# Three pieces for each feed-forward half, small steps between groups of blocks, and scatters straight from SBUF

## What was changed

- Each feed-forward half runs in three pieces, of one, two and one batch (128, 192 and 128 blocks), each with its own z_sorted and e_out. Routing and scattering go by single batches (a "unit", u = 0 to 7).
- Routing (R), attention (A) and combining (C) become small steps, and most are placed between the quads of the block loops. GpSimd's order follows from it.
- The normalised rows stay in SBUF (zs, two buffers of a batch) and are scattered from there; z_rows is gone. The first fill of z_sorted with zeros is 128 + 192 + 128 blocks.
- To make room, eo holds two quads where it held two octs and is stored a quad at a time; wdn has two buffers where it had three; gat is a ring of three granules of 4 gathers. Attention works on half a batch of transposed tokens. Side steps share banks S0 and S1.
- The loads of rows are issued from ScalarE's queue, and ScalarE evicts both halves of the transposed rows (VectorE did one of them).

```diff
+PIECES = [(f, part) for f in range(2) for part in ((0,), (1, 2), (3,))]
+UNITS = 2 * B
+BLKS = [len(part) * TILES * TOPK + E for _, part in PIECES]
+QUADS = [n // QB for n in BLKS]
+OCTS = [n // OB for n in BLKS]
+QUAD0 = [sum(QUADS[:p]) for p in range(len(PIECES))]
+OCT0 = [sum(OCTS[:p]) for p in range(len(PIECES))]
...
+GRAN = 4
+RING = 3
...
+def route_steps(u):
+    p, i = piece_of(u)
+    yield "ln_f", u
     for s in range(PAIRS + 3):
+        if s < PAIRS or s >= 3:
+            yield "rt1", u, s
+        if 1 <= s < PAIRS + 2:
+            yield "rt2", u, s
+    yield "top", u
+    yield "rank", u
+    if i == len(PIECES[p][1]) - 1:
+        for k in range(i + 1):
+            yield "slots", p, k
+        yield "table", p
+    for s in range(3):
+        yield "wts", u, s
+def combine_steps(u):
+    for j in range(TILES):
+        for h in range(TOPK // GRAN):
+            yield "tile", u, j, h
+def block_steps(p, *placed):
+    due = sorted((a + (z - a) * (i + 1) / (len(steps) + 1), k, i, step)
+                 for k, (a, z, steps) in enumerate(placed) for i, step in enumerate(steps))
+    yield "begin", p
+    for q in range(QUADS[p]):
+        yield "quad", p, q
+        while due and due[0][0] < q + 1:
+            yield due.pop(0)[3]
+    yield "end", p
+    for _, _, _, step in due:
+        yield step
...
 def schedule():
...
+    R = [list(route_steps(u)) for u in range(UNITS)]
+    A = [list(attend_steps(b)) for b in range(B)]
+    C = [list(combine_steps(u)) for u in range(UNITS)]
+    yield from R[0]
+    yield from R[1]
+    yield "scale", 0
+    yield "scale", 1
+    yield from R[2]
+    yield from block_steps(0, (0, 24, R[3]))
+    yield from block_steps(1, (16, 33, C[0]), (34, 48, A[0]))
+    yield from block_steps(2, (0, 15, R[4]), (2, 18, C[1]), (18, 32, A[1]), (18, 32, C[2]))
+    yield from R[5]
+    yield from A[2]
+    yield from block_steps(3, (0, 12, R[6]), (0, 16, C[3]), (16, 32, A[3]))
+    yield from R[7]
+    yield from block_steps(4, (24, 42, C[4]))
+    yield from block_steps(5, (0, 17, C[5]), (17, 32, C[6]))
+    yield from C[7]
+POOL_ORDER = "S0 S1 S2 S3 C0 C1 C2 S4 C3 S5 S6 S7 C4 C5 C6 C7".split()
...
-        wdn = sb("wdn", [P, 3, 2, D])
+        wdn = sb("wdn", [P, 2, 2, D])
...
-        eo = sb("eo", [P, 2, OB, D])
-        gat = sb("gat", [P, HT_TILES, D])
-        zr = sb("zr", [P, 2, 2, D])
+        eo = sb("eo", [P, 2, QB, D])
+        zs = sb("zs", [P, 2, TILES, D])
+        gat = sb("gat", [P, RING, GRAN, D])
+        zra = sb("zra", [P, 2, D])
...
                 if g >= 2:
+                    sp.wait_ge(eb_full, g - 1)
                 for j in range(QB):
+                    sp.dma_start(wdn[(j % 2) * I:(j % 2 + 1) * I, g % 2, j // 2, :],
+                                 w_dn[bass.ds(e[j], 1)].rearrange("o i c -> (o i) c")).then_inc(wdn_in[g % 2], GOLD)
...
+            def store_quad(p, q):
+                g = QUAD0[p] + q
+                sp.wait_ge(ea_used, g + 1)
+                sp.wait_ge(eb_used, g + 1)
+                o, j = q // 2, QB * (q % 2)
+                dst = e_out[PIECES[p][1]][o * OB * P:(o + 1) * OB * P, :].rearrange("(p j) c -> p j c", j=OB)
+                sp.dma_start(dst[:, j:j + QB, :], eo[:, g % 2, :, :]).then_inc(eo_out[g % 2], GOLD)
...
+            sp.wait_ge(zero_set, 1)
+            for i in range(1, len(parts)):
+                for k in range(fills(i)):
+                    fill(sp, i, k)
...
+                    if q >= 2:
+                        store_quad(p, q - 2)
...
+                part = PIECES[p][1]
+                if u < B:
+                    pool.wait_ge(zero_out[p], fills(p) * GOLD)
+                pool.wait_ge(idx_done, u + 1)
+                pool.wait_ge(z_done[0], (u + 1) * PAIRS)
+                for j in range(TILES):
                     for k in range(TOPK):
-                        pool.indirect_dma_start(z_sorted[n % 2], bass.IndirectOffsetOnAxis(idx[:, n % 2, j, k:k + 1], 0),
-                                                gat[:, j, :], None, bounds_check=SLOTS - 1,
-                                                oob_is_err=False).then_inc(scattered[j], GOLD)
...
+                        pool.indirect_dma_start(z_sorted[part], bass.IndirectOffsetOnAxis(idx[:, u % B, j, k:k + 1], 0),
+                                                zs[:, u % 2, j, :], None, bounds_check=BLKS[p] * P - 1,
+                                                oob_is_err=False).then_inc(scattered[u % 2], GOLD)
+            def gather(u):
+                p, i = piece_of(u)
+                part = PIECES[p][1]
+                last = QUAD0[p] + QUADS[p]
+                for k in range(2):
+                    pool.wait_ge(eo_out[k], GOLD * last // 2)
+                for j in range(TILES):
+                    for h in range(TOPK // GRAN):
+                        g = granule(u, j, h)
+                        if g < RING:
+                            for k in range(len(parts)):
+                                pool.wait_ge(zero_out[k], fills(k) * GOLD)
+                        else:
+                            pool.wait_ge(combined, g - RING + 1)
+                        for k in range(GRAN):
+                            at = h * GRAN + k
+                            pool.indirect_dma_start(gat[:, g % RING, k, :], None, e_out[part],
+                                                    bass.IndirectOffsetOnAxis(idx[:, u % B, j, at:at + 1], 0),
+                                                    bounds_check=BLKS[p] * P - 1,
+                                                    oob_is_err=False).then_inc(gathered[g % RING], GOLD)
...
+            for name in POOL_ORDER:
+                (scatter if name[0] == "S" else gather)(int(name[1]))
...
+            def load_rows(p, o):
+                g = OCT0[p] + o
+                if o == 0:
+                    for u in units_of(p):
+                        act.wait_ge(scattered[u % 2], TILES * TOPK * GOLD * (u // 2 + 1))
+                if g >= 2:
+                    act.wait_ge(zb_full, 2 * (g - 1))
+                nc.scalar.dma_start(rows[:, g % 2, :, :],
+                                    z_sorted[PIECES[p][1]][o * OB * P:(o + 1) * OB * P, :].rearrange("(p j) c -> p j c", j=OB)
+                                    ).then_inc(rows_in[g % 2], GOLD)
...
-                act.wait_ge(za_full, g + 1)
                 if g:
                     act.wait_ge(gu_full, g)
-                nc.scalar.activation(zT[:, 0:2, :, :].rearrange("p j k t -> p (j k t)"), bank[ZA][:],
-                                     ACT.Copy).then_inc(za_used, 1)
+                for k, done, free in ((0, za_full, za_used), (1, zb_full, zb_used)):
+                    act.wait_ge(done, g + 1)
+                    nc.scalar.activation(zT[:, 2 * k:2 * k + 2, :, :].rearrange("p j k t -> p (j k t)"),
+                                         bank[(ZA, ZB)[k]][:], ACT.Copy).then_inc(free, 1)
             def evict_e(g):
                 act.wait_ge(ea_full, g + 1)
-                if g >= 4:
-                    act.wait_ge(eo_out[g // 2 % 2], GOLD * (g // 4))
-                else:
-                    act.wait_ge(zero_out[1], ZPARTS * GOLD)
-                b = QB * (g % 2)
-                nc.scalar.activation(eo[:, g // 2 % 2, b:b + QB - 1:2, :], bank[EA][:].rearrange("p (j c) -> p j c", j=2),
+                if g >= 2:
+                    act.wait_ge(eo_out[g % 2], GOLD * (g // 2))
+                nc.scalar.activation(eo[:, g % 2, 0:QB - 1:2, :], bank[EA][:].rearrange("p (j c) -> p j c", j=2),
                                      ACT.Copy).then_inc(ea_used, 1)
...
-            def evict_z(g):
-                dve.wait_ge(zb_full, g + 1)
-                if g:
-                    dve.wait_ge(gu_full, g)
-                nc.vector.tensor_copy(zT[:, 2:4, :, :].rearrange("p j k t -> p (j k t)"), bank[ZB][:]).then_inc(zb_used, 1)
...
+            def combine(u, j, h):
+                g = granule(u, j, h)
+                t = (u % B) * TILES + j
+                dve.wait_ge(gathered[g % RING], GRAN * GOLD * (g // RING + 1))
+                if g:
+                    dve.wait_ge(combined, g)
```

More of the change, by code:

```diff
@@ L35, with piece_of, units_of @@
 GOLD = 16
+GRAN = 4
+RING = 3
 RW = E + 1 + 2 * I
 MAGIC = float(0x5F3759DF)
-ZCOPY = 2 * OB * D
-ZPARTS = BLK * D // ZCOPY
+ZCOPY = RING * GRAN * D
 WPARTS = 8
-assert BLK % OB == 0 and BIG > SLOTS
+assert all(n % OB == 0 for n in BLKS) and BIG > SLOTS
 S0, S1, ZA, ZB, GU, HT, EA, EB = range(8)
+def piece_of(u):
+    f, b = u // B, u % B
+    p = next(i for i, (g, part) in enumerate(PIECES) if g == f and b in part)
+    return p, PIECES[p][1].index(b)
+def units_of(p):
+    f, part = PIECES[p]
+    return [f * B + b for b in part]
 def attend_steps(b):
     yield "ln_a", b
[L48 to L53, removed]
     for c in range(2):
+        for i in range(2):
+            yield "za", b, c, i
+            yield "za_out", b, c, i
         for m in range(KC):
@@ L89, in spread @@
```

(138 more changed lines are left out.)

562 lines of the change are left out of this document (207 added, 355 removed).

## The program it belongs to

```python
# x: (4, 1024, 256); layernorm over the last axis, eps 1e-5
x = x + 0.5 * ffn(layernorm(x))
x = x + attn(layernorm(x))
x = x + 0.5 * ffn(layernorm(x))        # the same weights

def attn(x):                           # linear recurrence, no softmax
    r, k, v = sigmoid(x @ Wr.T), x @ Wk.T, x @ Wv.T
    scale = exp(pos[:, None] * log(sigmoid(decay))[None, :])
    state = cumsum(k * v / clip(scale, 1e-10), axis=1) * scale
    out = r * state                    # (B, 1024, 256)
    normed = (out - mean) * rsqrt(var + 1e-5) * gn_weight + gn_bias   # mean, var of a whole batch
    return normed @ Wo.T

def ffn(h):                            # 64 experts, 64 wide, the top 8 of each token
    shared = sigmoid(h @ gate.T) * ((silu(h @ sg.T) * (h @ su.T)) @ sd.T)
    top_vals, top_idx = top_k(softmax(h @ router.T), 8); top_vals /= sum(top_vals)
    return shared + sum over the 8 experts e of top_vals[e] * ((silu(h @ g_e.T) * (h @ u_e.T)) @ d_e.T)
```

## Where the time went without the edit

| what | value |
|---|---|
| time, median of 3 | 1921.11 us (1916.76 to 1926.54) |
| the profiled execution's own time, its span | 1940.49 us, 1938.2 us |
| mean granted TensorE clock | 0.813 of full speed |
| busy: PE, DVE, ACT, POOL | 1165.6, 1018.1, 454.8, 1052.3 us |
| matmul instructions of the 192 quads: L994, L1015, L979, L1003 | 3072, 1536, 1536, 384 |
| gathers L487, scatters L472, of 128 KB each | 512 (1040 ns each), 512 (995 ns each) |
| DMA traffic | 484.17 MB, mean 250 GB/s |

### One profiled run, no edit

How to read it: one execution, slowest core, us unless ns; L and a number is a source line. 1 busy time by engine, 2 the same in 40 slices (tenths; PEclk the granted TensorE clock), 3 DMA queues, 4 the chain that set the end, 5 groups by cost and what they waited for, 6 DMA issues and landing times.

```text
span 1938.2 us, 28376 instructions
## 1 busy us (share of the span) xinstructions
PE 1165.6 (60%) x7656; PEld 931.4 (48%) x7656; DVE 1018.1 (53%) x2659; ACT 454.8 (23%) x889; POOL 1052.3 (54%) x1041
## 2 busy tenths in 40 slices
PE   0423326899977878744654585488997777781000
PEld 0312215777766767513342344377786666670000
DVE  1355362444447675476866765644443766542333
ACT  0322202233322222303031223133332222220000
POOL 2037777773047760175744776577503676305776
PEclk9765567999989999876876787699998999896555
DMA  9596978999889998643432444499987999783333
GB/s 394 226 349 250 382 286 275 367 383 344 267 260 337 332 312 271 205 131 97 139 111 84 147 142 149 171 358 374 365 278 253 321 337 338 240 279 122 111 106 97
DMA packets 175094, 484.17 MB, mean 250 GB/s; under 512 B 34464, under 2 KB 108640, under 8 KB 146144
## 3 DMA queue, kind: packets, MB, share of 16 engines
q1 hardware_dynamic: 124064, 322.91, 48.7%
q0 software_dynamic: 50880, 159.45, 23.9%
HBM read 249.44 MB, written 232.78 MB: 249 GB/s over the span
## 4 chain that ended last, share of the span: by engine, by line
PE 17%; issue 13%; DVE 12%; DMA 8%; POOL 7%; SPq 3%; ACT 2%; POOLq 0%; DVEq 0%; ACTq 0%
POOL gat L487 7%; DMA rows<-z_sorted 5%; DVE X L686 4%; PE bank L994 4%; PE bank L1015 3%; PE bank L1038 3%; PE bank L979 2%; SPq L347 2%; PE bank L1057 1%; DMA e_out<-eo 1%; PE bank L1088 1%; DVE bn L706 1%; DMA gat<-e_out,idx 1%; DMA wdn<-in_w_dn_dram 1%; PE bank L1074 0%
## 5 line engine op out<-in xcount | busy, mean ns | idle before, releaser
L487 POOL DMA_INDIRECT gat<-e_out,idx x512 | 532.7, 1040 | 557.2 <-issue 422.0
L472 POOL DMA_INDIRECT z_sorted<-gat,idx x512 | 509.4, 995 | 319.7 <-DVE idx L858 164.5
L994 PE MATMUL bank<-wgu,zT 128*128 x3072 | 415.6, 291 | 22.5 <-issue 17.8
L994 PEld LDWEIGHTS bank<-wgu,zT 128*128 128x128 f32 x3072 | 377.9, 201 | 89.7 <-issue 89.7
L686 DVE SCALAR_TENSOR_TENSOR X<-gat,w,X 128x256 f32<-128x256 f32 x512 | 249.5, 487 | 168.3 <-DMA gat<-e_out,idx 152.1
L1015 PE MATMUL bank<-wdn,hT 64*128 64x256 f32 x1536 | 223.1, 410 | 91.0 <-DVE hT L662 85.5
L979 PE MATMUL bank<-ident,rows 128*128 128x128 f32 x1536 | 210.3, 282 | 93.9 <-DMA rows<-z_sorted 75.7
L979 PEld LDWEIGHTS bank<-ident,rows 128*128 128x128 f32 x1536 | 180.1, 146 | 104.5 <-DMA rows<-z_sorted 55.7
L1015 PEld LDWEIGHTS bank<-wdn,hT 64*128 64x128 f32 x1536 | 136.2, 190 | 135.8 <-DVE hT L662 96.3
L679 DVE COPY eo<-bank 128x512 f32<-128x512 f32 x192 | 132.8, 692 | 130.2 <-PE bank L1015 74.8
L662 DVE COPY hT<-bank 128x256 f32<-128x256 f32 x192 | 81.1, 423 | 221.7 <-PE bank L1003 215.7
(11 more groups left out here) (143 smaller groups left out, 961.0 us busy)
## 6 DMA issues: line engine op xcount, KB each, us to landing
rows<-z_sorted SPq DMA_DIRECT2D x96, 1024.0 KB
e_out<-eo SPq DMA_DIRECT2D x96, 1024.0 KB
wdn<-in_w_dn_dram SPq DMA_DIRECT2D x768, 64.0 KB
z_sorted<-eo POOLq DMA_DIRECT2D x12, 2048.0 KB, 36.9
z_sorted<-eo SPq DMA_DIRECT2D x12, 2048.0 KB, 24.2
z_rows<-zr SPq DMA_DIRECT2D x32, 256.0 KB, 3.8
gat<-z_rows SPq DMA_DIRECT2D x8, 1024.0 KB, 5.6
wgu<-in_w_gu_dram SPq DMA_DIRECT2D x8, 1024.0 KB, 16.3
```

Source lines behind the costliest of these rows:

```text
L472: pool.indirect_dma_start(z_sorted[n % 2], bass.IndirectOffsetOnAxis(idx[:, n % 2, j, k:k + 1], 0), gat[:, j, :], None, bounds_check=SLOTS ...
L487: pool.indirect_dma_start(gat[:, (j % 2) * TOPK + k, :], None, e_out[n % 2], bass.IndirectOffsetOnAxis(idx[:, n % 2, j, k:k + 1], 0), boun ...
L994: mm = nc.tensor.matmul(bank[GU][:, j * P:(j + 1) * P], zT[:, j, kc, :], wgu[:, kc * P:][:, bass.ds(e[j], P)], start=(kc == 0), stop=(kc = ...
```

## Measured

The kernel now needs 16.9% more time.

The changed kernel takes 2246.61 us (median of 4 runs, 2239.29 to 2267.95), the kernel before beside it 1923.82 us: ratio 1.169, 95% interval 1.161 to 1.177. The forecast was 1872 us.

The account below looks back on a forecast made before the run. TensorE was taken to set the block loops' pace at 4.85 us a quad. The terms gave 1921 - 95 - 140 - 55 + 155 + 65 + 30 = 1881 us, lowered to 1872, 8 times in 10 between 1775 and 1960.

Parts of the forecast that it names:

- put at 65 us: All block loops: tighter store queue and one more ScalarE eviction add 0.3 us on each of 224 quads, 65 us.
- its worst case: Block loops: SyncE's store and expert-load queue sets 5.5 us a quad, not 5.15, and interleaved attention still stalls; about 1960 us.
- A gain of 55 us: Start: first block begins after three routings and one scatter, near 245 us instead of 300, despite 59 MB of zeros.
- The forecast for the middle: Between the old loops: 490 us become about 170 alone plus about 180 added to loops, a gain of 140.
- the higher clock of the middle: Middle: TensorE runs at a higher clock, a reason to lean from 1881 to 1872 us.
- a gain of 95: End: gathers for one batch instead of two, 86 us in place of about 175; gain near 95 with the drain.
- 32 padded quads, 155 us: Block loops: 32 more quads at 4.85 us add 155 us.

## Looking back

### Why the prediction was wrong

**The main cause: a ring through two entries of SyncE's queue, put at 65 us and worth over 200.** The change halves the output buffer eo to two quads, halves each store, and leaves two buffers for the expert down weights. SyncE then issues, after each down product, four expert loads and only behind them the store of a finished quad. With the store issued ahead of the loads, and nothing else altered, the changed kernel went from 2246.6 to 2032.5 us, and VectorE's wait for stores fell from 494.2 to 109.3 us. The landings did not get shorter (5.0 us in the mean, then 5.6); a finished quad waited 2.5 us for its store's issue and not 7.7. The same two buffer edits in the old kernel, without the pieces and the small steps, took it from 1926.5 to 2277.2 us, of which up to 120 us can be row loads that stand in the same queue there. The output buffer alone cost 51 us there: with the third weight buffer the loads wait for a down product one quad older, and a finished quad waited 1.8 us for its store's issue.

**The step that failed.** The prediction saw the queue: 3.3 us of expert loads ahead of each store, a wait for the down product, and about one quad for the store to land. It then put 0.3 us on each of 224 quads, and 5.5 us a quad in its worst case, without closing the loop. Closed, from the start of one down product to the start of the one two quads later, it reads: down product 1.1 us, issue of the loads 2.4 to 3.1, landing of the store from the start of its issue 3 to 7, eviction 0.7, hT (the transposed hidden values that the product multiplies) 0.4, and some 0.3 between them. Two rounds in the trace of the changed kernel took 8.6 and 11.8 us, with landings of 3.0 and 6.9 us; two quads of TensorE's work in the old loop are 9.7 us. So the ring wins wherever the landing takes over some 4.5 us, which it did for 133 of the 224 stores. The old trace gave a hint: its 96 stores of 1 MB, most of them right behind a row load, landed in 10.9 us in the median, and half of that, as an estimate for half the bytes, is over 4.5. The changed kernel took 6.2 us a quad in the piece with the fewest small steps, and 5.2 with the store first. The new order of the queue is not free either: TensorE then waits 75 us for expert weights that land last, where it waited for none.

**The start.** A gain of 55 us was forecast, by the three routings and one scatter ahead of the first block. The first block began only 37 us earlier (its silu at 273.8 us, before at 310.3). The term counted the bytes of the zero fills but not their place in the queue: SyncE's fills were issued until 170 us, the stores of the decay tables stood behind them, and ScalarE waited 95.7 us for the first table. The table was ready at 118.2 us; its two stores were issued from 170.4 us and landed at 202.8 and 206.1, beside the last fill's 203.6. Issued from ScalarE's queue at 116.6 us they landed by 134.2, while SyncE's fills went on landing until 218.5. The Trainium skill, "DMA: Bandwidth & Descriptors", section "Queues, rings and completion order", states that on each DMA engine descriptors are consumed in ring order; the trace agrees, with the tables' two stores landing 32 us after their issue behind the fills of their own queue, and after 11 and 17 us from the other queue. Issuing the tables from ScalarE, on top of the store ahead of the loads, moved the first block from 274.7 to 217.9 us and gave 60 us. With that the start gained 92 us, more than was forecast.

**A wait that the prediction left out.** The normalised rows now stay in two buffers that the scatter reads. Routing 3, placed early among the quads of the first piece, must wait until the scatter of unit 1 has landed, and with engines in order TensorE stood for 57 us behind it although the next quads were ready. The changed kernel has this wait too, 55.8 us. Placed after quad 15, with the other two edits in, routing 3 gave 42 us back, to 1930.8 us.

**Small steps between quads.** The forecast for the middle was 490 us before, 170 alone and 180 in the loops after. Three attentions and two routings in later loops were those 180 us. With the three losses mended (the store ahead of the loads, the tables issued by ScalarE, routing 3 later; 1930.8 us), the pieces that hold them take 286.3, 247.6 and 238.0 us; less 47, 31 and 31 quads at 4.85 us that is 58 + 97 + 88 = 243 us, combines included. What stayed alone was sized well, 180 us for 170. From the last silu of one loop to the first of the next the old middle is 444 us: the window of 490 held 46 us of block loop at its two ends. So the middle gains 444 - 180 - 243, some 20 us, where 140 were forecast; 46 us of the difference are the window, 10 the part alone and 63 the steps. (The combines of the first two batches stood in a loop before as well, and cost some 26 us there, 249.4 against 223.3, which by rights go to the gain.) The prediction also leaned on the higher clock of the middle; it did rise (granted clock 0.88 of full speed around the third piece of the mended kernel, 0.75 in the old middle), and the steps still cost this much.

**What held.** The end fell from 190 to 103 us; a gain of 95 was forecast, 87 came. The two routings and the attention that stayed alone took 180 us, and 170 had been put on them.

**The balance.** From the kernel before to the changed one, in spans of the profiled executions (each the longest of its kernel, 21 and 17 us over the median): start -37, middle alone -264, end -87, all block pieces +697, turns between pieces +19: together +328 us, 1938.2 to 2266.2. With the three losses mended: -95, -264, -89, +423, +16, together -9 us. The new order itself is therefore worth nothing measurable here (1930.8 beside 1926.5 us, one run each; eleven other timed runs of the kernel before lie between 1916.8 and 1931.8): what the idle middle and end gave was paid for 32 padded quads, 155 us, and for the steps inside the loops. Of the 243 us some 150 are TensorE's own work: it was busy for 618 us in those three pieces, and 109 quads at the 4.3 us of the old loop are 469. Not settled: for whom it waited in the rest, and what ScalarE's third eviction costs, which no run took out.

### What to carry to other kernels

Before you shrink a buffer, write down the whole ring that frees it, with every queue entry that stands ahead of the freeing transfer and what that entry waits for, and divide by the number of buffers; the slack of each part alone says nothing. Put the store that frees a buffer ahead of loads that wait for later work, and look then whether those loads come too late, and keep small urgent transfers out of a queue that holds bulk fills. A small step put between blocks must have all its inputs and its buffer free when its turn comes, since a wait in it stops every block behind it.

### What the runs showed of the hardware

- A 512 KB store landed 3 us after its issue (1764.34 to 1767.3), and 6.9 us when a 1 MB row load had been issued 0.8 us earlier from ScalarE's queue (1768.13 to 1774.99). Over the changed kernel's 224 stores: the 15 issued within 1.5 us behind a row load landed in 8.5 us in the median (6.8 to 10.1), the 150 without one in the 3 us before them or while they were under way in 4.3 us (2.6 to 7.6). The Trainium skill, "DMA: Bandwidth & Descriptors", section "Issuing engines are not separate DMA queues", states that transfers run on the same 16 DMA engines and interleave, whichever engine issued them; the trace agrees. It also calls the issue time that a second issuer saves "usually small relative to the DMA itself"; in this case four expert loads took 2.4 to 3.1 us to issue, as long as the undisturbed landing of the store behind them.
- A wait total can be large at little cost: with the small eo and three weight buffers in the old kernel the two evicting engines waited 379 and 258 us for stores, and the kernel lost only 51 us.
